# Panel coefficients summed over tiles on VectorE, and eigenvalue counts in two levels, in a four-layer graph kernel

### Which function is being tuned?

```python
def _L2_gnn_ref(features, A, W1, b1, W2, b2):
    deg = jnp.sum(A, axis=0) + jnp.sum(A, axis=1) - jnp.diagonal(A)
    d_inv_sqrt = jnp.where(deg > 0, jax.lax.rsqrt(deg), 0.0)
    L = jnp.diag(deg) - A
    L_norm = d_inv_sqrt[:, None] * L * d_inv_sqrt[None, :]
    _, U = jnp.linalg.eigh(L_norm)
    agg = jnp.einsum('mn,bnd->bmd', U.T, features)
    h = jax.nn.relu(agg @ W1 + b1)
    out = h @ W2 + b2
    return jnp.einsum('nm,bmd->bnd', U, out)
```

### Which lines change?

Three parts. In steps with seven or eight tiles (`wide`), VectorE multiplies the panel's 2s vectors with x for all tiles and sums over the tiles (`tsum`, 2s numbers on each partition); TensorE then sums over partitions with one group of four matmuls, placed before the product of the third tile from the end, instead of four for each tile. `prodc` and `corr` move behind `gx`. In `eigenvalues`, the count of grid points under each eigenvalue no longer compares all 64 rows of 112 points: it first counts, for every eigenvalue, the rows whose last point is under it, then fetches that one row by a matmul with a one-hot matrix and counts inside it. In the recurrence, the wait of VectorE on the signs goes, and the wait on the shifted points moves from the sixth to the seventh row of a group.

```diff
+        wide = lambda T: T >= 7
@@ tridiagonalise, TensorE
-                            for t in range(T):
-                                last = four(coefs(s), A[:, b + t, XC:XC + 1].broadcast_to([P, 32]), w_v(b + t, s), start=(t == 0), stop=(t == T - 1))
-                            last.then_inc(coefs_ready, 1)
+                            if not wide(T):
+                                for t in range(T):
+                                    last = four(coefs(s), A[:, b + t, XC:XC + 1].broadcast_to([P, 32]), w_v(b + t, s), start=(t == 0), stop=(t == T - 1))
+                                last.then_inc(coefs_ready, 1)
                         for t in range(first, T):
+                            if s and wide(T) and t == T - 3:
+                                pe.wait_ge(tile_sums, r + 1 if s0 else r)
+                                four(coefs(s), ones[:, 0:32], tsum[:, 0:2 * s]).then_inc(coefs_ready, 1)
                             product(t)
@@ tridiagonalise, VectorE
                                     norm(b, norm_part)
+                            if s and wide(T):
+                                f_s_t = prodc[:, 0:T * 2 * s].rearrange("p (f s t) -> p f s t", f=2, t=T)
+                                if r:
+                                    dve.wait_ge(w_ready, r)
+                                V_.tensor_tensor(f_s_t, A[:, b:NT, N + NB_P:N + 3 * NB_P].rearrange("p t (f s) -> p f s t", f=2)[:, :, 0:s, :],
+                                                 X.unsqueeze(1).unsqueeze(1).broadcast_to([P, 2, s, T]), ALU.mult).then_inc(chain, 1)
+                                links += 1
+                                after(links)
+                                V_.tensor_reduce(tsum[:, 0:2 * s], prodc[:, 0:T * 2 * s].rearrange("p (c t) -> p c t", t=T), AX_X, ALU.add).then_inc(tile_sums, 1)
+                            if r:
                                 dve.wait_ge(pivot_ready, r)
...
-                            if s:
+                            if s and not wide(T):
                                 dve.wait_ge(coefs_ready, r + 1 if s0 else r)
                                 k_c = mark(V_.tensor_tensor(c3(prodc), v_w(b)[:, :, :, 0:s], spread(coefs(s)), ALU.mult))
...
+                            if s and not wide(T):
                                 after(k_c)
                                 k_c = mark(V_.tensor_reduce(corr[:, act_t], c3(prodc), mybir.AxisListType.XY, ALU.add))
...
                             k_t = mark(V_.scalar_tensor_tensor(out=gx[:, act_t], in0=X, scalar=inv[:, 0:1], in1=H_, op0=ALU.mult, op1=ALU.add))
+                            if s and wide(T):
+                                dve.wait_ge(coefs_ready, r + 1 if s0 else r)
+                                k_c = mark(V_.tensor_tensor(c3(prodc), v_w(b)[:, :, :, 0:s], spread(coefs(s)), ALU.mult))
+                                after(k_c)
+                                mark(V_.tensor_reduce(corr[:, act_t], c3(prodc), mybir.AxisListType.XY, ALU.add))
                             dve.wait_ge(mv_ready, r + 1)
@@ eigenvalues, ScalarE: its half of the count goes
-                    for c in range(1, FILLS, 2):
-                        act.wait_ge(spread_ready, c + 1)
-                        for t in range(NT):
-                            nc.scalar.activation(junkA[:, :], spread[c % 4], ACT.Sign, bias=kbias[:, t:t + 1], scale=-1.0, accum_out=below[:, t, c:c + 1]).then_inc(row_done, 1)
-                            act.wait_ge(row_done, c // 2 * NT + t + 1)
@@ eigenvalues, TensorE
-                    for c in range(FILLS):
-                        if c >= 4:
-                            pe.wait_ge(odds if c % 2 else evens, (c - 4) // 2 + 1)
-                        for r in range(ROWS):
-                            i = c * ROWS + r
-                            last = nc.tensor.matmul(spread[c % 4][:, r * W:(r + 1) * W], ident[:, i:i + 1].broadcast_to([P, P]), Sg[:, :], start=True, stop=True)
-                        last.then_inc(spread_ready, 1)
+                    nc.tensor.matmul(spread[0][:, 0:HP], Sg[:, W - 1:W].broadcast_to([P, P]), ident[:, 0:HP], start=True, stop=True).then_inc(ends_spread, 1)
+                    pe.wait_ge(diag_ready, 1)
+                    for h in range(2):
+                        last = nc.tensor.matmul(pairs[h][:, :], S["ones"][:, 0:P], marks[:, h * (NT // 2):(h + 1) * (NT // 2), :].rearrange("p t m -> p (t m)"), start=True, stop=True)
+                    last.then_inc(full_spread, 1)
+                    pe.wait_ge(chosen_ready, 1)
+                    for t in range(NT):
+                        last = nc.tensor.matmul(spread[t // 4][:, (t % 4) * W:(t % 4 + 1) * W], chosen[0:HP, t * P:(t + 1) * P], Sg[0:HP, :], start=True, stop=True)
+                    last.then_inc(rows_fetched, 1)
@@ eigenvalues, VectorE, in a recurrence group
-                            if s == 3:
-
-                                dve.wait_ge(sgn_done, it * PACK + (q * NG + y + 1))
-                            if s == 5:
+                            if s == 6:
 
                                 dve.wait_ge(shifted_ready, it * PACK + (q * (NG + 2) + y + 2))
@@ eigenvalues, VectorE, the count
-                for c in range(0, FILLS, 2):
-                    dve.wait_ge(spread_ready, c + 1)
-                    for t in range(NT):
-                        link(V.scalar_tensor_tensor(out=junkV[:, :], in0=spread[c % 4], scalar=kth8[:, t:t + 1], in1=flat1[:, :], op0=ALU.is_le, op1=ALU.mult,
-                                                    accum_out=below[:, t, c:c + 1]))
...
+                link(V.tensor_tensor(flat(HP), spread[0][:, 0:HP].unsqueeze(1).broadcast_to([P, NT, HP]), kth8[:, :].unsqueeze(2).broadcast_to([P, NT, HP]), ALU.is_le))
+                link(V.tensor_reduce(full[:, :], flat(HP), AX_X, ALU.add))
+                link(V.tensor_scalar(full[:, :], full[:, :], float(HP - 1), None, ALU.min))
+                V.tensor_tensor(marks[:, :, :], ident[:, :].unsqueeze(1).broadcast_to([P, NT, P]), full[:, :].unsqueeze(2).broadcast_to([P, NT, P]), ALU.mult).then_inc(diag_ready, 1)
+                dve.wait_ge(full_spread, 1)
+                for h in range(2):
+                    last = V.tensor_scalar(chosen[:, h * 512:(h + 1) * 512], pairs[h][:, :], place[:, :], None, ALU.is_equal)
+                last.then_inc(chosen_ready, 1)
+                dve.wait_ge(rows_fetched, 1)
+                for h in range(2):
+                    ks = slice(h * (NT // 2), (h + 1) * (NT // 2))
+                    last = V.tensor_tensor(flat(W)[:, ks, :], spread[h][:, 0:NT // 2 * W].rearrange("p (t w) -> p t w", w=W), kth8[:, ks].unsqueeze(2).broadcast_to([P, NT // 2, W]), ALU.is_le)
+                link(last)
+                link(V.tensor_reduce(idx[:, :], flat(W), AX_X, ALU.add))
+                V.scalar_tensor_tensor(out=idx[:, :], in0=full[:, :], scalar=float(W), in1=idx[:, :], op0=ALU.mult, op1=ALU.add).then_inc(idx_ready, 1)
```

More of the change, by code:

```diff
@@ L187, in tridiagonalise @@
         pair = sb("pair", [P, NB_P, 2]); inv = sb("inv", [P, 2])
-        prodb = sb("prodb", [P, NT * 2 * NB_P]); prodc = sb("prodc", [P, NT * 2 * NB_P]); tr = sb("tr", [P, NT * 32])
+        prodb = sb("prodb", [P, NT * 2 * NB_P]); prodc = sb("prodc", [P, NT * 2 * NB_P]); tsum = sb("tsum", [P, 2 * NB_P]); tr = sb("tr", [P, NT * 32])
         Cw = sb("Cw", [P, NT, NB_P]); Hw = sb("Hw", [P, NB_P, NT]); Mw = sb("Mw", [P, NB_P, NT]); hot2 = sb("hot2", [P, NB_P]); half_M = sb("half_M", [P, NB_P, NT])
@@ L203, in tridiagonalise @@
                  "sM_ready", "vm_ready", "v_ready", "w_ready", "kappa_part", "kappa_ready", "z_ready", "c_ready", "Bn_ready", "pool_step", "chain",
-                 "fl_ready", "Cf_ready", "sum_ready", "gx_ready", "t_ready", "vmc_ready", "zh_ready", "norm_again")
+                 "fl_ready", "Cf_ready", "sum_ready", "gx_ready", "t_ready", "vmc_ready", "zh_ready", "norm_again", "tile_sums")
         handles = tuple(sem(n) for n in names)
@@ L207, in tridiagonalise @@
          sM_ready, vm_ready, v_ready, w_ready, kappa_part, kappa_ready, z_ready, c_ready, Bn_ready, pool_step, chain,
-         fl_ready, Cf_ready, sum_ready, gx_ready, t_ready, vmc_ready, zh_ready, norm_again) = handles
+         fl_ready, Cf_ready, sum_ready, gx_ready, t_ready, vmc_ready, zh_ready, norm_again, tile_sums) = handles
         numbers = sorted(h.num for h in handles)
@@ L1506, in eigenvalues @@
     GRID = HP * W
-    ROWS = 4
-    FILLS = HP // ROWS
     NPASS = REFINE + 1
@@ L1513, in eigenvalues @@
         a1 = sb("a1", [P, N + 1]); a2 = sb("a2", [P, N]); bd = sb("bound", [P, 4]); width = sb("width", [P, NPASS + 1])
-        frac = sb("frac", [P, B, PTS]); grid = sb("grid", [P, W]); kth = sb("kth", [P, B]); kth8 = sb("kth8", [P, NT]); kbias = sb("kbias", [P, NT])
+        frac = sb("frac", [P, B, PTS]); grid = sb("grid", [P, W]); kth = sb("kth", [P, B]); kth8 = sb("kth8", [P, NT]);
         x = sb("x", [P, B, PTS]); lo = sb("lo", [P, B]); base = sb("base", [P, 1])
```

(34 more changed lines are left out.)

### What does the profiler show before the change?

The page is one execution under the profiler, slowest core; times in us unless marked ns, Lnnn a source line. Parts: engine busy times, 40 slices in busy tenths (PEclk is TensorE's granted clock), DMA queues, the critical chain, the costliest instruction groups (busy, mean ns, idle before and its releaser), DMA issues. The chain is left out here.

```text
span 9048.8 us, 333441 instructions
## 1 busy us (share of the span) xinstructions
PE 5619.6 (62%) x138898; PEld 3811.5 (42%) x138898; DVE 6694.3 (74%) x32749; ACT 2714.4 (30%) x7811; POOL 1213.5 (13%) x5408
## 2 busy tenths in 40 slices
PE   5696888777788878777776555344433430046956
PEld 2364555555566666666565544011000000033446
DVE  3566666677777777887888888888888889954055
ACT  1442111111111111111113344566666640011046
POOL 0000111121222222222223333000000000000000
PEclk8898999999999999998775555555555555578989
DMA  1000000000000000000000000000000000000000
GB/s 38 1 1 20 4 4 4 4 4 4 4 4 4 4 4 4 4 4 4 4 4 4 4 4 4 0 0 0 0 0 0 0 0 0 0 0 1 0 19 19
DMA packets 24626, 42.17 MB, mean 5 GB/s; under 512 B 2464, under 2 KB 20128, under 8 KB 23200
## 3 DMA queue, kind: packets, MB, share of 16 engines
q1 hardware_dynamic: 23200, 21.70, 0.8%
HBM read 17.50 MB, written 4.19 MB: 2 GB/s over the span
## 5 line engine op out<-in xcount | busy, mean ns | idle before, releaser
L331 PE MATMUL tri_y<-L 128*32 128x256 f32 (+7 forms) x36792 | 1915.5, 337 | 18.6 <-issue 10.1
L331 PEld LDWEIGHTS tri_y<-L 128*32 128x32 f32 x36792 | 1157.3, 119 | 251.7 <-issue 44.6
L441 ACT ACTIVATE tri_mu<-tri_ring,tri_tiny 128x1 f32<-128x1 f32 x990 | 258.8, 261 | 1872.1 <-PE tri_ring L295 1872.1
L1605 PE MATMUL ev_pairs<-ev_sgn,ident 128*128 128x448 bf16 x1024 | 428.5, 573 | 580.3 <-ACT ev_sgn L1570 580.3
L1729 DVE SCALAR_TENSOR_TENSOR ev_seq<-ev_seq,ev_rowG,ev_u 128x112 f32<-128x112 f32 x2048 | 682.8, 333 | 90.7 <-DVE ev_u L1714 2.0
L444 ACT ACTIVATE tri_sM<-tri_half_M,tri_s 128x8 f32<-128x8 f32 (+5 forms) x767 | 228.6, 298 | 1435.4 <-DVE tri_s L661 1435.4
L1714 DVE TENSOR_TENSOR ev_u<-ev_shifted,ev_seq 128x112 f32<-128x112 f32 x2048 | 560.5, 274 | 86.9 <-DVE ev_seq L1736 14.3
L1559 ACT ACTIVATE ev_shifted<-ev_x,ev_rowG 128x112 f32<-128x112 f32 x2112 | 613.2, 373 | 31.4 <-DVE ev_rowG L1686 31.4
L295 PE MATMUL tri_ring<-L 128*32 128x32 f32 (+25 forms) x35704 | 596.1, 205 | 1.2 <-issue 1.1
L295 PE MATMUL tri_k<-tri_kp,tri_half 128*32 128x1 f32 x6136 | 190.0, 183 | 631.5 <-DVE tri_x L670 630.0
L295 PEld LDWEIGHTS tri_ring<-L 128*32 128x32 f32 x35704 | 512.1, 117 | 1.4 <-issue 1.4
(11 more groups left out here) (667 smaller groups left out, 14129.8 us busy)
## 6 DMA issues: line engine op xcount, KB each, us to landing
adj<-in_adj_dram SPq DMA_DIRECT2D x12, 1024.0 KB, 8.1
x<-in_x_dram SPq DMA_DIRECT2D x8, 512.0 KB, 7.2
out_dram<-x SPq DMA_DIRECT2D x8, 512.0 KB, 6.6
gcn_w<-in_L_gnn_W_dram SPq DMA_DIRECT2D x2, 128.0 KB, 2.2
spec_w<-in_L_gnn_W_dram SPq DMA_DIRECT2D x2, 64.0 KB, 2.0
dot_wt<-in_L_gnn_W_dram SPq DMA_DIRECT2D x1, 64.0 KB, 1.7
dot_rows<-in_L_gnn_b_lin_dram SPq DMA_DIRECT2D x1, 64.0 KB, 2.7
dot_rows<-in_L_gnn_b_dram SPq DMA_DIRECT2D x1, 64.0 KB, 3.8
```

Of the source, the lines that this page charges most:

```text
L331: last = nc.tensor.matmul(y[32 * g:32 * g + 32, 0:T * 32], A[:, b + t, XC:XC + 1].broadcast_to([P, 32]), cols, start=(t == 0), stop=(t == ...
L441: nc.scalar.activation(mu[:, :], sigma, ACT.Sqrt, bias=tiny[:, :]).then_inc(root_ready, 1)
L1605: last = nc.tensor.matmul(sums[h], S["ident16"][:, :], sgn[:, h * (GRP // 2) + k:(h + 1) * (GRP // 2) + k, :].rearrange("p s w -> p (s w)" ...
```

### How fast was the old version?

| | |
|---|---|
| time, median of three runs | 9074.54 us (9060.8 to 9084.09) |
| profiled execution | 9050.87 us, span 9048.8 us |
| TensorE matmul busy | 5619.6 us, 62% |
| VectorE busy | 6694.3 us, 74% |
| ScalarE busy | 2714.4 us, 30% |
| GpSimd busy | 1213.5 us, 13% |

### Did it help?

The edit saved 1.0% of the run time.

The changed kernel took 8979.67 us, median of four runs (8965.36 to 8985.49), against 9079.32 us for the kernel before (9060.8 to 9085.54): a ratio of 0.9897, 95% interval 0.9883 to 0.9911, or 100 us less. Forecast were 8955 us in a range of 8900 to 9020.

What follows compares the result with a forecast made beforehand. In wide steps TensorE's product was taken to end last, with VectorE the limit from about 20 columns. Savings of 84 + 29 + 10 = 123 us off 9074.5, a little back for late steps, gave 8955 us, range 8900 to 9020.

Steps and rivals of the forecast that it cites:

- 84 for the panels: Panels of eight and seven tiles: 12 us and 9 us saved a panel, 4 x 12 + 4 x 9 = 84 us.
- 39 for the rest: Eigenvalue part: 29 us saved in the counting and 10 us in the recurrence.
- Early steps: Early wide steps of a panel: small matmuls leave the product's way, VectorE's new work fits idle time; 0.55 us saved per eight-tile step.
- Late steps: Wide steps from about 20 columns: VectorE becomes the limit; 0.1 us left at 26 columns, a loss after that.
- the strongest way to slower: Wide steps: multiply reading tiles innermost takes four times the row's time, VectorE bounds nearly all; about 9120 us, slower chance 0.05.
- The count: Counting of grid points in the eigenvalue part: 44 us falls to some 15 us with two levels, 29 us less.
- The recurrence: Recurrence of the eigenvalue part: one wait goes that opens a 0.10 us gap; over 256 groups, not all showing it, 10 us.

### Why was the prediction right in sign and range, and where its sum was off?

The change took 100 us off, 9079.3 to 8979.7 us, ratio 0.9897 (0.9883 to 0.9911). The main cause is not the sums on VectorE but the eigenvalue part: with that part alone the kernel took 9014.1 against 9071.0 us, 57 us by the medians, of which the stages in the traces show 40.6 us for the count and 10.3 us for the recurrence. The sums on VectorE, added to that, gave 34 us more; the kernel before took 8 us less in the series of that comparison than beside the changed kernel, which is why 57 and 34 don't reach 100. The forecast of 123 us had it the other way round, 84 for the panels and 39 for the rest. That the total came out near was in part luck: the panels gave 50 us less than forecast and the eigenvalue part 18 more.

**Early steps: right.** I had counted 0.55 us a step of eight tiles for the small matmuls taken out of the product's way. Such steps fell from 6.15 to 5.62 us up to 18 columns (a step's columns are the earlier reflectors of its panel), with 56 matmul instructions fewer and TensorE busy 4.38 instead of 4.93 us; steps of seven tiles from 5.24 to 4.78 us up to 11 columns. Up to 16 columns the changed kernel's steps are 87 us shorter in all than those of the kernel with the eigenvalue part alone.

**Late steps: the step of the prediction that failed.** I had said that VectorE becomes the limit from about 20 columns on and that little is lost behind that point, 12 us a panel of 32 steps saved for eight tiles and 9 for seven. Against the kernel with the eigenvalue part alone, the panels of eight tiles gave 9.4 us each (864.7 to 827.1 us for four), those of seven lost 0.9 us each (746.7 to 750.2). With the sums kept to the first 16 columns of a panel the kernel took 8926.3 us, 53 us less than the changed one, and the panels of eight and seven tiles 1513.1 instead of 1577.3 us: 98 us less than with the old form throughout, of which the changed kernel gave back 64, 54 of them in steps past 16 columns. Three things made these dear:

- With seven tiles there was less idle time to fill, and I had read it only from steps of eight. At 26 columns VectorE stood idle 0.66 and 0.57 us with eight tiles, but 0.61 us and nothing with seven. VectorE became the limit at about 18 columns with eight tiles, near what I had said, but at 10 with seven. There, at 26 columns, the new multiply and reduction took 0.83 and 0.53 us, 0.75 us more than the idle 0.61, and the step grew from 5.40 to 6.11 us at the full clock. At the price of the panel multiply, 0.51 us each, they would still not have fitted.
- VectorE's new multiply reads the panel across tiles and took 0.89 us for 416 elements, where I had put the 0.57 us of the multiply that reads along rows. With the order turned round the multiply took 0.59 us, but the reduction behind it 0.97 instead of 0.59, and the time was the same, 8983.8 us. I had this as the strongest way to slower, with four times the price; the price was 1.6 times. The Trainium skill, page "SBUF — State Buffer", section "Door 1: The DMA port swizzle (why `[64,N]` ≈ `[32,N]`)", has a note that SBUF is read in lines of 16 bytes and that each step to a new line costs; the trace agrees in these two instructions, but not in a reduction of pairs 448 bytes apart, which took no longer than a contiguous one (0.38 against 0.37 us for 224 elements).
- TensorE's clock, of which the prediction said nothing. Where VectorE became the limit, TensorE stood idle longer (1.4 to 1.8 us a step with 20 to 24 columns, instead of 1.25), and in about every second late step of eight tiles its granted clock was down to a mean of 0.77, partly at 1.2 instead of 2.4 GHz: 128 matmuls took 6.08 instead of 4.41 us and the step 7.33 us. With eight matmuls on constants added behind the products, whose result nobody reads, the clock stayed at 1.00 in the steps with 21 and 23 columns, they fell to 5.94 and 6.15 us, and the kernel to 8960.4 us, 19 us less. The low clock came back in part from 25 columns on, so the clock's share of the loss is more than that. The page "TensorE: Matmul & The Clock Gate" of the Trainium skill, section "What's actually happening", says that the gate sets the clock by how busy the array was of late; the trace agrees in direction, since the low clock came with the idle steps and went, in part, with the filling.

How the loss divides can be estimated from the traces. If each step past 16 columns at the low clock is given the median length of those with as many columns that ran at the full clock (in the changed kernel and in the one with the added matmuls), these steps get 16.2 us shorter with eight tiles and 14.5 us with seven. At the full clock the new form then costs nothing more than the old one past 16 columns with eight tiles (377 against 378 us) and 32 us more with seven (356 against 324). No run divides those 32 between the dearer multiply and the other new work of VectorE.

**The count: mechanism right, size off.** I had put 44 us for the old count and 15 for the new one, 29 saved; it was 56.7 to 16.1 us from the sign sums to the next points. The row that I read held one of the two pairs of PSUM banks that the count used, 32 of 64 passes on VectorE, and so ended before the stage did. It could have been seen there: 32 passes of 0.68 us are 22 us, and the row spans 40. The new count was as priced, its longest part two products of 512 columns in fp32, 3.78 us at a granted clock of 0.50.

**The recurrence: right.** 10 us were forecast for a wait that opened a gap of 0.10 us, and the four passes are 10.3 us shorter; the gap, which stood in 128 of 256 groups, is gone from all of them, at 0.04 us like its neighbours.

### What carries over to other kernels?

Moving work from a limiting engine into another's idle time pays only while that idle time lasts, and in a loop whose work grows with its index that is a range of indices: here the same kernel with the new form for the first 16 columns alone took 8926 us against 8980. Find the index at which the second engine's idle time is used up, for each shape of the loop (here at 18 columns with eight tiles and at 10 with seven), and switch where the new step becomes longer than the old one (24 and 17 columns at the full clock). When TensorE stops being the limit, price its clock too: read the granted clock of single steps, not of the stage. And before a stage is priced by one tile's rows, see when its next consumer starts: the row may hold only part of the buffers in rotation.

### What did the runs show of the hardware?

- Reading eight tiles in the inner loop cost VectorE 0.3 to 0.4 us at 416 fp32 elements, for rows of the panel (multiply 0.89 against 0.57 to 0.59 us) and for a stride of 208 bytes in a small buffer (reduction 0.97 against 0.59 us). A stride alone need not cost: a maximum over pairs 448 bytes apart in the recurrence took 0.38 us for 224 elements, the same as 0.37 us for a sum of 224 contiguous ones. Which shape pays was not tried.
- In a loop of steps of about 6 us TensorE's granted clock can fall in every second step. In one panel of eight tiles a step of 5.80 us with TensorE busy for 4.38 ran at 1.00, the next had a mean of 0.77 and took 7.33 us, and the two kinds then alternated. The runs give no single idle time at which it falls: in the first panel of seven tiles three steps in a row with 1.55 to 1.76 us idle ran at 1.00 before one at 0.74.
